# A two-layer transformer kernel: loops written out, GpSimd's scaling held back, one VectorE product in front of a copy

## The chip, the cores and the metric

The kernel runs on one core of one Trainium2 chip. The metric is the device time of one execution in microseconds; the profile of one execution stands beside it. Engines are named as in the profile: PE (TensorE's matmuls) and PEld (its weight loads), DVE (VectorE), ACT (ScalarE), POOL (GpSimd), SP (SyncE, which issues every DMA here).

## The reference, cut to what matters

Four sequences of 1024 rows of 128 numbers go through two blocks, all in fp32.

```python
# layer 0
h = layernorm(x) * (1 + ca) + sa
x = x + ga * retention(h, Wq, Wk, Wv, Wg, Wo)        # 4 heads, a state carried from chunk to chunk
h = layernorm(x) * (1 + cb) + sb
x = x + gb * experts(h, ...)                         # 16 small experts per 16-wide slice, the best two weighted
# layer 1
h = layernorm(x) * (1 + ca) + sa
q, k, v = ... per head                               # 16 heads of width 64
p = softmax(causal(q @ k.T))
x = x + ga * sum over heads of W @ (p @ v)
h = layernorm(x) * (1 + cb) + sb
gate, up = fp4(h) @ fp4(w_gate).T, fp4(h) @ fp4(w_up).T       # 352 columns each
x = x + gb * (fp4(silu(gate) * up) @ fp4(w_down).T)           # fp4: scaled by blocks of 16, rounded
```

## The kernel before

The program is written by hand, engine by engine; every order on an engine is the order of its code, and engines meet only at counted semaphores. `b` is one of four sequences (batches). There are four stages in time: retention (`retention_batches`, until about 245 us of the span), routing of the experts (until about 376), the experts themselves (`chunk`, eight of them, until about 690), and attention with the last feed-forward (until the end).

Before, most stages run their batches in a hardware loop (`eng.Fori`): the loop's variable lies in a register, so the numbers that waits compare against are worked out by register instructions. The first and the last turn of a stage mostly stand outside the loop and have constants in their waits.

In attention the four batches are already written out. Within a batch the 16 heads are taken in eight pairs (`pair`). Pair 0 and pair 7 stand alone with constants; pairs 1 to 6 are three turns of a loop whose body is two pairs (`pairs_of_batch`, L579). A pair has eight steps, one for each tile of 128 rows. The order in one step:

- PE: the scores of the step's tile for both heads (`scores_of`, L1376), which wait for DVE's maximum of the step before; then, for the step before, the transposes of the probabilities (`turn_probs`, L1416), around the product with the values of two steps before (`values_of`, L1392). In steps 0 to 2 two projections of the next pair follow each (`project_next`, L1341 and L1344: q and k of half 0, of half 1, then v of both halves).
- DVE: the masked row maximum of both heads (`masked_max`, L1791), its half of the copies of transposed probabilities (`take_turned`, L539), its copies of projections (`take_projection`, L559: number 5, the second half of v, comes in step 2).
- ACT: the exponentials (L989), the other copies (L537, L557).

From batch 1 on, each pair also does one tile of 128 rows of the *previous* batch's feed-forward (`tile`), with one PSUM bank (`FFN_BANK`) used again and again: step 0 PE turns the rows, step 1 `gate_tile` on PE (L1484) and tanh on ACT (L1039), step 2 `gate_tile` on DVE (L1858: gate times its sigmoid, read from the bank), then `up_tile` on PE (L1488), which overwrites the bank and so waits for it; step 3 `hidden_tile` on DVE (L1864 and the scale, L465 to L467); step 4 `quantise_magic` on DVE (L472, L474, L475, 352 columns); step 5 `quantise_hidden_tile`; steps 6 and 7 the quantising of the next tile's rows and the update of x.

The softmax's division is done late. After pair n the inverses of its denominators are turned by PE and copied by ACT in pair n + 1, SP stores them and spreads them over the partitions (`spread_inverses`, into the single buffer `scale_y`, a part of `mod_rows`), and POOL multiplies the pair's part of yT by them (`scale_values`, L805, four instructions). The next pair's inverses go into `scale_y` only when POOL has finished; the sum over heads (L1529) at the end of the batch reads yT.

Of the kernel before, what the change touches and what calls it, by code (L numbers as in the profile page):

```python
# [48 lines left out]
ONE = 1  # L49
# [22 lines left out]
def block_model_kernel(nc, io, out):  # L72
    ctx = ExitStack()
    with ctx:
# [499 lines left out]
        def pairs_of_batch(eng, b, pair):  # L574

            pair(AP * b, 0, 0, False, 0, None)
            with eng.Fori(0, AP // 2 - 1) as i:  # L579
                pair(AP * b + 2 * i + 1, 2 * i + 1, 1, True, i + 1, 2 * i)  # L580
                pair(AP * b + 2 * i + 2, 2 * i + 2, 0, True, i + 1, 2 * i + 1)
            pair(AP * b + AP - 1, AP - 1, 1, True, None, AP - 2)


        @block.sync
        def _(sp):
# [62 lines left out]
            widen(0, 0)  # L649
            with sp.Fori(1, B - 1) as b:  # L650
                store_weights(b)
                spread_parts(b + 1)
# [6 lines left out]
            widen(1, 1)  # L659
            with sp.Fori(1, B) as b:  # L660
                for c2 in range(2):

                    sp.wait_ge(e["comb"], ONE + 2 * b + c2 - 1)
                    widen(c2, 2 * b + c2)
# [35 lines left out]
            attention_transfers(0)  # L700
            with sp.Fori(1, B) as b:
                attention_transfers(b)
                sp.wait_ge(h["x"], ONE + TB * b)
                sp.dma_start(out[ds(b - 1, 1), :, :].rearrange("o (t p) d -> p (o t) d", p=P),
                             x[:, ds(TB * (b - 1), TB), :]).then_inc(x_stored, 16)
# [15 lines left out]
        def retention_batches(eng, retention):  # L721
            with eng.Fori(0, B - 1) as b:
                retention(b, b + 1)
            retention(B - 1, None)
# [3 lines left out]
        def _(pool):  # L728
# [55 lines left out]

            with pool.Fori(0, B) as b:
                rstd_of_batch(pool, 1, b)

            with pool.Fori(0, B) as b:
                weigh_groups(pool, b)

            with pool.Fori(0, B) as b:
                rstd_of_batch(pool, 2, b)
# [4 lines left out]
            def scale_values(b):  # L797

                for p in range(AP):
                    pool.wait_ge(a["bc"], ONE + 32 * (AP * b + p + 1))  # L800
                    for part in range(4):
                        cols = slice(part * GW // 2, (part + 1) * GW // 2)
                        if part % 2 == 0:
                            pool.wait_ge(a["y"], ONE + 2 * (AP * b + p) + part // 2 + 1)
                        pool.tensor_tensor(yT[:, p, cols], yT[:, p, cols], scale_y[:, cols], ALU.mult).then_inc(a["scaled"], 1)  # L805
# [24 lines left out]
            feed_rows(0)  # L830
            with pool.Fori(1, B - 1) as b:
                scale_values(b)
                rstd_of_batch(pool, 3, b)
                feed_rows(b)
# [11 lines left out]
        def _(act):  # L846
# [84 lines left out]
            vectors(0)  # L931
            with act.Fori(0, B - 1) as b:
                vectors(b + 1)
                routing(b)
# [17 lines left out]

            with act.Fori(0, GH) as j:
                gelu_group(0, j)
            with act.Fori(1, NG * B) as c:
                for j in range(2):
                    gelu_group(c, j)
                gelu_group(c, 2, (0, 1))
                take_sums(c - 1)
                gelu_group(c, 2, (2, 3))  # L960
                with act.Fori(3, GH) as j:
                    gelu_group(c, j)
# [135 lines left out]
        def _(pe):  # L1098
# [127 lines left out]
            logits(0)  # L1226
            with pe.Fori(0, B - 1) as b:
                vectors(b + 1)
                logits(b + 1)
                turn_weights(b)  # L1230
# [73 lines left out]
            def chunk(c, c2, first=False, last=False):  # L1304
# [4 lines left out]
                else:  # L1309
# [3 lines left out]
                    head_group(GH * c + 3, after_half=lambda half: project_sums(c - 1, (2 * half, 2 * half + 1)))  # L1313
                with pe.Fori(4, GH - last) as j:
                    head_group(GH * c + j)
# [5 lines left out]
            chunk(1, 1)  # L1321
            with pe.Fori(1, B - 1) as b:
                chunk(2 * b, 0)
                chunk(2 * b + 1, 1)
# [280 lines left out]
        def _(dve):  # L1605
# [129 lines left out]
            split_vectors(0)  # L1735
            with dve.Fori(0, B - 1) as b:
                for g in range(NG):
                    norm_group(dve, 1, e, b + 1, g)
                route_groups(dve, b)
                split_vectors(b + 1)  # L1740
# [13 lines left out]
            def chunk(b, c2, before):  # L1754
# [8 lines left out]
                apart(dve)  # L1763
                with dve.Fori(4, GH) as j:
                    weighted(c, c2, j)

            chunk(0, 0, None)
            chunk(0, 1, (0, 0))
            with dve.Fori(1, B) as b:
                chunk(b, 0, (b - 1, 1))  # L1770
# [9 lines left out]
            def attention_batch(b, first, next_b):  # L1780
# [21 lines left out]
                def pair(n, p, parity, prev, next_turn, tile):  # L1802
                    for step in range(TB):
# [7 lines left out]
                        if not first and not prev and step < NG:  # L1811
                            apart(dve)
                            measure_group(dve, a, NG * (b - 1) + step, b - 1, step)
                        if next_turn is not None:
                            for m in AHEAD.get(step, ()):
# [6 lines left out]
                        if tile is not None and not first:  # L1822
                            m = TB * (b - 1) + tile
                            if step == 2:
                                gate_tile(m)
                            if step == 3:
# [261 lines left out]
```

## Time and profile before

| | |
|---|---|
| time, median of 3 runs | 2076.51 us (2076.23 to 2082.06) |
| profiled execution | 2080.88 us |
| its span, first to last instruction | 2079.1 us |
| PE busy in the span | 1853.7 us |
| DVE busy | 1299.5 us |
| ACT busy | 1072.8 us |
| POOL busy | 285.2 us |
| from 690.00 to 2079.00 us (attention and last feed-forward) | 1389.00 us, PE busy 1302.75 |

Times in rows are microseconds from the start of the span. The profiled execution's time is 1.8 us above its span; the median of the runs is 4.4 us below it. PE's busy time is that of matmuls with modelled ends: where a matmul is shown longer than its work, a wait can lie under it.

### The profile page before, as it was taken

The numbers are of one execution on the slowest core, as the hardware profiler recorded it, in microseconds if no ns is written. First come the engines' busy times: TensorE is split into PE (matmuls) and PEld (weight loads), VectorE is DVE, ScalarE is ACT, GpSimd is POOL, SyncE is SP. The second block draws the span as 40 slices with busy tenths as digits, with TensorE's granted clock in tenths as the row PEclk, the third lists the DMA queues.
The fourth block names the chain that finished last, engine by engine and source line by source line (L and its number), as shares of the span: only waits on it lengthen the run. The fifth ranks groups of instructions, "written<-read, shape, count | busy, mean of one in ns | idle before, by whom it ended". The sixth has DMA issues, their size and how long they took to land.

```text
span 2079.1 us, 41510 instructions
## 1 busy us (share of the span) xinstructions
PE 1853.7 (89%) x13137; PEld 1121.3 (54%) x13137; DVE 1299.5 (63%) x3168; ACT 1072.8 (52%) x2212; POOL 285.2 (14%) x341
## 2 busy tenths in 40 slices
PE   6888742799999899999999999999999999999975
PEld 3555421122222366666766666766666676666664
DVE  5777698234334455555766767567667656676668
ACT  2333211778888466665455555355555545555521
POOL 2444522100000001010201001020001020010010
PEclk9999865899999999999999999999999999999986
DMA  3000069979986101011001001010010000100100
GB/s 110 1 0 0 5 114 159 115 90 112 111 102 71 33 16 29 14 28 25 5 16 29 14 15 29 13 28 15 14 26 16 15 25 16 26 18 15 29 11 21
DMA packets 79144, 79.58 MB, mean 38 GB/s; under 512 B 5944, under 2 KB 59708, under 8 KB 78893
## 3 DMA queue, kind: packets, MB, share of 16 engines
q1 hardware_dynamic: 79021, 78.09, 23.5%
q8 instruction: 59, 0.97, 0.2%
q14 instruction: 64, 0.52, 0.1%
HBM read 70.06 MB, written 7.60 MB: 37 GB/s over the span
## 4 chain that ended last, share of the span: by engine, by line
PE 70%; issue 12%; DVE 9%; ACT 3%; DMA 2%; POOL 2%; SPq 1%; DVEq 0%; ACTq 0%; POOLq 0%; PEldq 0%
PE banks L1376 16%; PE banks L1416 15%; PE banks L1392 13%; PE banks L1341 5%; PE banks L1251 5%; PE banks L1260 5%; PE banks L1344 3%; PE banks L1529 3%; ACT arena L945 2%; DMA parts_dram<-arena 1%; PE banks L1283 1%; PE banks L1488 1%; POOL arena L781 1%; DVE arena L539 1%; PE banks L1484 1%
## 5 line engine op out<-in xcount | busy, mean ns | idle before, releaser
L1791 DVE CUSTOM_DVE_ANT_0 arena<-banks,mod_rows 128x640 f32<-128x640 f32 (+7 forms) x512 | 369.6, 755 | 185.9 <-PE banks L1376 141.0
L989 ACT ACTIVATE arena<-arena 128x640 f32<-128x640 f32 (+7 forms) x512 | 392.6, 770 | 102.4 <-DVE arena L1791 100.0
L1376 PE MATMUL banks<-arena 64*128 64x512 f32 (+3 forms) x1536 | 358.9, 520 | 8.6 <-DVE arena L1791 7.3
L1416 PE MATMUL banks<-const,arena 128*128 128x128 f32 x2304 | 365.0, 286 | 1.8 <-ACT arena L989 0.9
L1416 PEld LDWEIGHTS banks<-const,arena 128*128 128x128 f32 x2304 | 247.0, 141 | 159.8 <-issue 144.3
L537 ACT ACTIVATE arena<-banks 128x512 f32<-128x512 f32 (+3 forms) x384 | 174.5, 489 | 284.2 <-PE banks L1416 284.2
L1392 PE MATMUL banks<-arena 128*64 128x128 f32 x4608 | 311.4, 280 | 3.3 <-DVE arena L539 3.1
L945 ACT ACTIVATE arena<-banks 128x1024 f32<-128x1024 f32 x256 | 248.2, 1021 | 53.8 <-PE banks L1251 50.6
L1392 PEld LDWEIGHTS banks<-arena 128*64 128x64 f32 x4608 | 249.5, 138 | 45.6 <-issue 43.1
L539 DVE COPY arena<-banks 128x512 f32<-128x512 f32 (+3 forms) x384 | 201.8, 553 | 98.8 <-PE banks L1416 95.4
L805 POOL TENSOR_TENSOR arena<-arena,mod_rows 128x256 f32<-128x256 f32 x128 | 96.3, 783 | 1113.1 <-DMA mod_rows<-inv_dram 1113.1
L1376 PEld LDWEIGHTS banks<-arena 64*128 64x128 f32 x1536 | 164.6, 186 | 145.7 <-issue 101.7
L1747 DVE SCALAR_TENSOR_TENSOR arena<-banks,const,arena 128x512 f32 (+1 forms) x128 | 95.8, 750 | 202.0 <-PE banks L1260 199.7
L1251 PE MATMUL banks<-arena 99*128 (+1 forms) x512 | 145.8, 387 | 6.3 <-PEq L1241 1.7
L1260 PE MATMUL banks<-arena 128*32 128x512 f32 x1024 | 137.2, 608 | 0.5 <-ACT arena L945 0.5
L559 DVE COPY arena<-banks 128x512 f32<-128x512 f32 x96 | 66.0, 688 | 110.1 <-PE banks L1341 71.3
L1341 PE MATMUL banks<-arena 128*128 128x512 f32 x256 | 123.3, 607 | 3.3 <-issue 2.2
L1251 PEld LDWEIGHTS banks<-arena 99*128 99x128 bf16 x512 | 34.0, 98 | 151.7 <-ACT arena L945 80.2
L989 ACT ACTIVATION_READ_ACCUMULATOR arena<-arena 128x1 f32 x512 | 97.2, 190 | 0.0
L557 ACT ACTIVATE arena<-banks 128x512 f32<-128x512 f32 x96 | 56.5, 588 | 46.0 <-PE banks L1341 41.3
L1222 PE MATMUL banks<-const,arena 128*128 128x128 f32 x32 | 8.7, 434 | 67.4 <-POOL arena L447 67.4
L1341 PEld LDWEIGHTS banks<-arena 128*128 128x128 f32 x256 | 46.4, 200 | 39.0 <-issue 35.8
(199 smaller groups left out, 2017.0 us busy)
## 6 DMA issues: line engine op xcount, KB each, us to landing
arena<-wT_dram SPq DMA_DIRECT2D x128, 256.0 KB, 18.2
mod_rows<-inv_dram SPq DMA_DIRECT2D x64, 256.0 KB, 4.2
arena<-in_qkv SPq DMA_DIRECT2D x34, 192.0 KB, 4.1
arena<-parts_dram SPq DMA_DIRECT2D x48, 128.0 KB, 5.5
parts_dram<-arena SPq DMA_DIRECT2D x8, 384.0 KB, 8.6
x<-in_x SPq DMA_DIRECT2D x4, 512.0 KB, 8.8
wT_dram<-arena SPq DMA_DIRECT2D x8, 256.0 KB, 4.6
arena<-in_r_const SPq DMA_DIRECT2D x1, 1536.0 KB, 6.7
```

The source lines that it names most:

```text
L537: eng.activation(to, frm, ACT.Copy).then_inc(a["t0_sb"], 1)
L539: eng.tensor_copy(to, frm).then_inc(a["t1_sb"], 1)
L805: pool.tensor_tensor(yT[:, p, cols], yT[:, p, cols], scale_y[:, cols], ALU.mult).then_inc(a["scaled"], 1)
L945: act.activation(hidden[:, u, :], banks[:, 2 * (u % 2):2 * (u % 2) + 2, :].rearrange("p n t -> p (n t)"), ACT.Gelu).then_inc(e["gelu"], 1)
L989: act.activation(row, row, ACT.Exp, bias=neg_max[:, u:u + 1], scale=-1.0, accum_out=denom[:, parity, u:u + 1]).then_inc(a["exp"], 1)
L1251: last = pe.matmul(bank(2 * (u % 2) + n), w1_stack[0:KST, pair * P:(pair + 1) * P], stack_flat[0:KST, ds(cj, 1), :].rearrange("k o t -> k ...
L1260: last = pe.matmul(bank(4 + half)[32 * n:32 * n + 32, :], w2_pairs[:, 4 * half + n, :], hidden[:, 2 * half + n // 2, n % 2 * GW:(n % 2 + 1 ...
L1341: last = pe.matmul(bank(to), w_qkv[:, parity, which, :], hT[:, g, :], start=True, stop=True)
L1376: last = pe.matmul(bank(2 * hh + at // GW)[:, 0:w], q_pair[head, parity, i * P:(i + 1) * P], k_pair[head, parity, at:at + w], start=True, ...
L1392: last = pe.matmul(bank(6)[hh * AD:(hh + 1) * AD, i % GT * P:(i % GT + 1) * P], v_pair[:, parity, kk, hh * AD:(hh + 1) * AD], probsT[:, 2 ...
L1416: last = pe.transpose(bank(turn_bank(i, hh, q))[:, kk % GT * P:(kk % GT + 1) * P], probs[:, 2 * (i % 2) + hh, kk * P:(kk + 1) * P], ident)
L1791: dve.tensor_tensor_reduce(out=probs[:, 2 * (step % 2) + hh, 0:w], in0=banks[:, 2 * hh:2 * hh + 2, :].rearrange("p n t -> p (n t)")[:, 0:w ...
```

## The change

Every `Fori` loop of every engine is written out by the generating program, so that each engine's code is straight and each wait compares with a constant. The order of the work in it is the same, but for two edits: POOL's scaling of pairs 0 to 5 of a batch also waits until DVE has done the first maximum of the pair after next, and in step 2 of a pair DVE's `gate_tile` stands in front of the copy of the projection.

```diff
@@ pairs_of_batch
             pair(AP * b, 0, 0, False, 0, None)
-            with eng.Fori(0, AP // 2 - 1) as i:
-                pair(AP * b + 2 * i + 1, 2 * i + 1, 1, True, i + 1, 2 * i)
-                pair(AP * b + 2 * i + 2, 2 * i + 2, 0, True, i + 1, 2 * i + 1)
-            pair(AP * b + AP - 1, AP - 1, 1, True, None, AP - 2)
+            for p in range(1, AP):
+                pair(AP * b + p, p, p % 2, True, (p + 1) // 2 if p + 1 < AP else None, p - 1)
@@ retention_batches, on PE, DVE, ACT and POOL
-            with eng.Fori(0, B - 1) as b:
+            for b in range(0, B - 1):
                 retention(b, b + 1)
...
@@ PE, chunk: the same in ACT's gelu loops, DVE's weighted loop, SP's and POOL's batch loops
-                with pe.Fori(4, GH - last) as j:
+                for j in range(4, GH - last):
                     head_group(GH * c + j)
...
@@ POOL, scale_values
                 for p in range(AP):
                     pool.wait_ge(a["bc"], ONE + 32 * (AP * b + p + 1))
+                    if p < AP - 2:
+
+                        pool.wait_ge(a["max"], ONE + 2 * TB * (AP * b + p + 2) + 1)
                     for part in range(4):
@@ DVE, pair
+                        if tile is not None and not first and step == 2:
+                            gate_tile(TB * (b - 1) + tile)
                         if next_turn is not None:
                             for m in AHEAD.get(step, ()):
...
                         if tile is not None and not first:
                             m = TB * (b - 1) + tile
-                            if step == 2:
-                                gate_tile(m)
                             if step == 3:
```

## Rows read from the trace of the kernel before

**Rows 1.** Windows (span columns): pairs 1-6 of batches 1, 2, 3; one pair.

```profile
core 0: us, PE busy (x) PEld busy (x) DVE busy (x) ACT busy (x) POOL busy (x), PEclk, DMA share, GB/s
1033.46:1276.81 243.35, 233.57 (x1819) 157.06 (x1819) 166.57 (x420) 134.77 (x325) 18.90 (x24) 0.99 0.08 19
1377.03:1614.95 237.92, 230.40 (x1819) 155.18 (x1819) 166.26 (x420) 134.96 (x325) 18.97 (x24) 1.00 0.08 19
1715.29:1955.59 240.30, 231.28 (x1820) 156.14 (x1819) 165.57 (x420) 134.45 (x325) 18.71 (x24) 1.00 0.08 19
...
1416.46:1456.15 39.69, 38.44 (x304) 25.88 (x304) 27.77 (x71) 22.46 (x55) 3.09 (x4) 1.00 0.09 20
```

**Rows 2.** Waits of the whole span: us in total, times, longest.

```profile
PE banks L1488 <- DVE arena L1858: 24.7, 21, 1.2
```

**Rows 3.** Timeline of PE in step 2 of a batch 2 pair.

```profile
1469.34 1.95 PE L1344 MATMUL banks<-arena 128*128 128x128 f32 x16
1472.50 0.86 PE L1488 MATMUL banks<-arena 128*128 128x352 f32 x2 [1.21 <-DVE arena L1858]
```

**Rows 4.** Timeline of DVE in the same step.

```profile
1471.33 0.69 DVE L559 COPY arena<-banks 128x512 f32<-128x512 f32 x1 [1.27 <-PE banks L1344]
1471.94 0.51 DVE L1858 SCALAR_TENSOR_TENSOR arena<-arena,banks 128x352 f32<-128x352 f32 x1
```

**Rows 5.** Timeline of ACT in the same step: the tanh.

```profile
1467.67 0.46 ACT L1039 ACTIVATE arena<-banks 128x352 f32<-128x352 f32 x1 [0.93 <-PE banks L1484]
```

**Rows 6.** Timeline of POOL: the scaling, in step 4 of that pair.

```profile
1480.80 3.30 POOL L805 TENSOR_TENSOR arena<-arena,mod_rows 128x256 f32<-128x256 f32 x4 [36.40 <-DMA mod_rows<-inv_dram]
```

**Rows 7.** Timeline of DVE, step 4: that pair; then pair 7, batch 3.

```profile
1481.29 0.75 DVE L474 TENSOR_SCALAR arena<-arena 128x352 uint32<-128x352 uint32 x1
...
1975.14 0.34 DVE L474 TENSOR_SCALAR arena<-arena 128x352 uint32<-128x352 uint32 x1
1975.52 0.83 DVE L475 TENSOR_SCALAR arena<-arena 128x352 f32<-128x352 f32 x1
```

**Rows 8.** Timeline of PE: scores of steps 4 and 7, that pair.

```profile
1476.00 1.51 PE L1376 MATMUL banks<-arena 64*128 64x512 f32 x8
...
1489.96 1.99 PE L1376 MATMUL banks<-arena 64*128 64x512 f32 x8
```

**Rows 9.** Timeline of PE, pair 7 of batch 3: scores, steps 4, 6, 7.

```profile
1970.09 1.45 PE L1376 MATMUL banks<-arena 64*128 64x512 f32 x8
...
1978.03 2.20 PE L1376 MATMUL banks<-arena 64*128 64x512 f32 x8
...
1983.35 1.99 PE L1376 MATMUL banks<-arena 64*128 64x512 f32 x8
```

**Rows 10.** Timeline of PE, a pair of batch 0: scores, step 6.

```profile
797.02 1.78 PE L1376 MATMUL banks<-arena 64*128 64x512 f32 x8
```

**Rows 11.** Timeline of DVE, step 4: first maximum, that pair; then pair 7.

```profile
1478.64 0.82 DVE L1791 CUSTOM_DVE_ANT_0 arena<-banks,mod_rows 128x640 f32<-128x640 f32 x1 [0.36 <-DVE arena L467]
...
1972.50 0.82 DVE L1791 CUSTOM_DVE_ANT_0 arena<-banks,mod_rows 128x640 f32<-128x640 f32 x1 [0.22 <-DVE arena L467]
```

**Rows 12.** Timeline of DVE: first maximum after the jump back, batches 1, 2.

```profile
1119.54 0.29 DVE L1791 CUSTOM_DVE_ANT_0 arena<-banks,mod_rows 128x128 f32<-128x128 f32 x1 [3.16 <-issue]
...
1459.81 0.29 DVE L1791 CUSTOM_DVE_ANT_0 arena<-banks,mod_rows 128x128 f32<-128x128 f32 x1 [0.51 <-issue]
```

**Rows 13.** DMA queues from 1416.46 to 1456.15: packets, MB, share.

```profile
q8 instruction: 2, 0.03, 0.3%
q14 instruction: 2, 0.02, 0.2%
```

**Rows 14.** Windows: retention of batch 2 (loop) and batch 3 (constants).

```profile
139.90:192.70 52.80, 46.11 (x209) 30.13 (x209) 37.35 (x107) 17.73 (x42) 24.91 (x33) 0.95 0.00 0
192.70:244.70 52.00, 45.97 (x212) 30.22 (x211) 35.58 (x101) 17.73 (x42) 23.92 (x33) 0.96 0.00 1
```

**Rows 15.** Timeline of ACT in the experts' first chunk.

```profile
403.23 3.90 ACT L945 ACTIVATE arena<-banks 128x1024 f32<-128x1024 f32 x4 [0.35 <-PE banks L1251]
```

More of the change, by code:

```diff
@@ L649, in _ @@
             widen(0, 0)
-            with sp.Fori(1, B - 1) as b:
+            for b in range(1, B - 1):
                 store_weights(b)
@@ L659, in _ @@
             widen(1, 1)
-            with sp.Fori(1, B) as b:
+            for b in range(1, B):
                 for c2 in range(2):
@@ L700, in _ @@
             attention_transfers(0)
-            with sp.Fori(1, B) as b:
+            for b in range(1, B):
                 attention_transfers(b)
@@ L783, in _ @@
             retention_batches(pool, retention)
-            with pool.Fori(0, B) as b:
+            for b in range(0, B):
                 rstd_of_batch(pool, 1, b)
-            with pool.Fori(0, B) as b:
+            for b in range(0, B):
                 weigh_groups(pool, b)
-            with pool.Fori(0, B) as b:
+            for b in range(0, B):
                 rstd_of_batch(pool, 2, b)
@@ L830, in _ @@
             feed_rows(0)
-            with pool.Fori(1, B - 1) as b:
+            for b in range(1, B - 1):
                 scale_values(b)
@@ L931, in _ @@
             vectors(0)
-            with act.Fori(0, B - 1) as b:
+            for b in range(0, B - 1):
                 vectors(b + 1)
@@ L951, in take_sums @@
                 act.activation(combT, bank(6), ACT.Copy).then_inc(e["combT"], 1)
-            with act.Fori(0, GH) as j:
+            for j in range(0, GH):
                 gelu_group(0, j)
-            with act.Fori(1, NG * B) as c:
+            for c in range(1, NG * B):
                 for j in range(2):
@@ L960, in _ @@
                 gelu_group(c, 2, (2, 3))
-                with act.Fori(3, GH) as j:
+                for j in range(3, GH):
                     gelu_group(c, j)
@@ L1226, in _ @@
             logits(0)
-            with pe.Fori(0, B - 1) as b:
+            for b in range(0, B - 1):
                 vectors(b + 1)
@@ L1321, in _ @@
             chunk(1, 1)
-            with pe.Fori(1, B - 1) as b:
+            for b in range(1, B - 1):
                 chunk(2 * b, 0)
@@ L1735, in _ @@
             split_vectors(0)
-            with dve.Fori(0, B - 1) as b:
+            for b in range(0, B - 1):
                 for g in range(NG):
@@ L1763, in chunk @@
                 apart(dve)
-                with dve.Fori(4, GH) as j:
+                for j in range(4, GH):
                     weighted(c, c2, j)
@@ L1768, in _ @@
             chunk(0, 1, (0, 0))
-            with dve.Fori(1, B) as b:
+            for b in range(1, B):
                 chunk(b, 0, (b - 1, 1))
```

## The prediction

> **What bounds the kernel now.** I read the windows by stage first. Two thirds of the span are attention, and there PE is busy in all but about 1.25 us of a pair's 39.69 us [rows 1]. So a change pays only if PE comes to its next matmul sooner. The waits then show one stall of PE that comes in almost every pair: 24.7 us in 21 waits, none longer than 1.2 us, all for DVE's product L1858 [rows 2]. The timelines of PE, DVE and ACT in one step 2 show how it arises. PE ends the last projection at 1471.29 (1469.34 + 1.95) and could go on with L1488, but starts it at 1472.50 [rows 3]. DVE had been idle for 1.27 us, waiting for that same projection; it then copies it (0.69 us) and only after that does L1858 (0.51 us) [rows 4]. The tanh that L1858 needs ended at 1468.13 (1467.67 + 0.46) [rows 5].
>
> A second loss hides under PE's modelled ends. From step 4 to step 7 PE's scores wait for DVE's maxima, and DVE has no pause: behind its chain of small instructions each maximum follows at once. In the middle of that chain L474 takes 0.75 us in a loop pair and 0.34 us in pair 7 of batch 3 [rows 7]; what differs is POOL, whose scaling starts at 1480.80 and runs for 3.30 us, over the slow one [rows 6]. In pair 7 it meets only L475, which then takes 0.83 us.
>
> **The gated product in front of the copy.** DVE's idle 1.27 us hold the 0.51 us of L1858, the tanh is there over 2 us earlier, and the copy still starts when the projection ends. PE therefore goes from the projection straight to L1488: 1.21 us less in a pair [rows 3]. What follows keeps its distance: DVE's next work, the maximum of step 3, waits for scores that PE issues behind L1488, so DVE ends the copy in time. This holds for pairs 1 to 6 of batches 1 to 3, 18 pairs, 21.8 us. The other 3 of the 21 waits (24.7 - 21.8 = 2.9 us) are those of pair 7, which has no projection and whose order does not change; they stay. No DMA hangs on L1858. Bounds: nothing, if another wait takes its place, and 21.8.
>
> **GpSimd's scaling two pairs on.** Its cover is step 0 of a pair, where DVE has maxima, copies from PSUM and one small reciprocal, and no TENSOR_SCALAR of 352 columns. Behind POOL's wait stand only its own four instructions and later pairs'; SP waits for them before it spreads the next inverses, but those come in step 3, and from the start of that pair to its step 4 go 1476.00 - 1456.15 = 19.85 us [rows 1, 8] against 3.30 us of scaling [rows 6], so neither SP's queue nor the load of weights behind it is held. Pairs 6 and 7 are scaled as before, so the sum over heads starts no later.
>
> What it is worth can be read by comparing steps 4 to 6. A loop pair takes 1489.96 - 1476.00 = 13.96 us for them [rows 8]; pair 7 of batch 3, with constants in its waits and with one of the two collisions, takes 1983.35 - 1970.09 = 13.26 us [rows 9]. That is 0.70 us for half of this edit and for the constants together. The second collision costs DVE another 0.83 - 0.34 = 0.49 us [rows 7], but PE can use only part of it: the scores of step 6 take 2.20 us there [rows 9] and 1.78 us where DVE is well ahead [rows 10]. I take 0.30 us of those 0.42. So 1.00 us a pair, 18.0 us over 18 pairs. Bounds: 0.3 us a pair, if only the constants help (5 us), and 1.12 us (20 us).
>
> By the Trainium skill, "SBUF — State Buffer", section "Who interferes with whom", a VectorE instruction in a two-port mode, or one with two inputs in SBUF, blocks against a GpSimd instruction reading SBUF, the second one for the first one's whole length. The first half agrees with 0.75 against 0.34 us. The second half speaks against any new place in which DVE adds two SBUF tensors; in step 0 it has none, so by the rule the sum is the same.
>
> **The loops written out.** Three effects, all in code order.
>
> (a) Waits on constants. Behind a chain, a maximum starts 0.36 us later in a loop pair and 0.22 us later in pair 7 [rows 11]. DVE runs without pause there, so this counts, but it is already in the 0.70 us.
>
> (b) The jumps back. In attention each batch jumps twice. In batch 1 the first maximum after the jump comes 3.16 us late, in batch 2 0.51 us [rows 12]. The six pairs of batch 2 take 237.92 us, those of batches 1 and 3 243.35 and 240.30 [rows 1]. The jumps thus cost 5.4 + 2.4 = 7.8 us, and they go. I don't add this by itself: the sum is 243.35 + 237.92 + 240.30 = 721.6 us before, against 18 pairs of 39.69 - 1.21 - 1.00 = 37.48 us, 674.6 us. That is 47.0 us less.
>
> (c) The other stages. A retention batch in the loop takes 52.8 us, the last one with constants 52.0, with a little less work in it [rows 14]. Between 0 and 0.8 us I take 0.5 for each of three: 1.5 us. In the experts ACT idles 0.35 us once per four activations (4.25 us) [rows 15]; 64 such groups bound this by 22 us. Most of it is PE's own work; the nearest row for a register in a wait is 0.14 us [rows 11], on another engine, which would be 9 us. In the first half of seven of the eight chunks PE also adds up the chunk before and has more to do than ACT, and ACT's next wait is computed while it is busy, so I take 2 us. Routing waits for transfers: 0.
>
> Against this stands code that must now be fetched while it runs. The trace prices it: the pair from 1416.46 to 1456.15 is run for the first time, its code arriving in two blocks on q8 and two on q14 [rows 13], and it takes the same 39.69 us [rows 1]. So 0.
>
> By the Trainium skill, "Runtime: NRT & Kernel Launch", section "Instruction fetch mechanics", fetching is sequential and hidden, and a taken branch out of the two resident blocks stalls. The trace agrees for batch 1 (3.16 us), less for batch 2 (0.51 us). By the rule straight code costs nothing, as in the sum.
>
> **Sum.** 47.0 + 1.5 + 2 = 50.5 us. The profiled execution would come to 2080.9 - 50.5 = 2030 us, and the median, 4.4 us below it, from 2076.5 to 2026 us.
>
> **The rivals.**
>
> 1. *The scaling's new place brings nothing to PE*, since ACT or the transposes set steps 5 and 6. For it: PE's ends are modelled, so I infer the wait and don't see it. Against it: pair 7. Only the constants stay, 0.3 us a pair: 18 x 0.7 = 12.6 us less gain, 2039 us.
>
> 2. *The moved product only moves the wait.* DVE's copy or PE's transpose L1360 could be late next. Against it: the 1.27 us of idle. Without its gain: 21.8 us more, 2048 us.
>
> 3. *Straight code starves an engine: slower.* The place is DVE or ACT at a block's border, when a block is asked for too late. The price is that of a missed block, 3.16 - 0.51 = 2.65 us [rows 12]. It decides from 50.5 / 2.65 = 19 such stalls on PE's path; with one in each of attention's 32 pairs (85 us) the time would be 2111 us. For it: the experts' code, fetched once per loop before, would now be fetched eight times over beside the spreading of the weights. Against it: rows 13, and that a fast stretch with DVE and PE both loading is there to see.
>
> 4. *The experts gain their 9 us or more*, since the chain ACT to PE and back closes once per group: 2026 - 8 = 2018 us.
>
> **Chances.** Forecast (2020 to 2034) 0.66; rival 1 0.13; rival 2 0.06; rival 3 0.06, of which 0.04 end slower; rival 4 0.09. The range takes in rivals 1 and 4 and leaves out 2 and 3: 2015 to 2041 us. A difference of 0.3% (6 us) is about what a measurement of this kernel can tell from no change. Faster 0.95, same 0.01, slower 0.04.
>
> **What the profile after should show.** PE's wait for L1858 falls from 24.7 to about 3 us in 3 waits. L474 and L475 take 0.34 us each in pairs 1 to 6, and POOL's L805 starts within step 0. All 18 pairs take the same 37.5 us, none with an idle of 3 us by "issue" on DVE. The window from 690 us on is about 47 us shorter. The prediction is wrong if steps 4 to 6 still take over 13.2 us (rival 1), if PE waits in step 2 for anything (rival 2), or if DVE or ACT show idle time by "issue" at regular distances (rival 3).

## The result and the profile after

The changed kernel takes 2015.37 us (median of 4 runs, 2013.74 to 2015.94) against 2076.37 us before (median of 4, 2073.90 to 2082.06). The ratio is 0.9701, 95% interval [0.9681, 0.9722]. The forecast was 2026 us: right in direction, but 10.6 us too small a gain, and below the 2020 to 2034 us that it gave for itself. The profiled execution went from 2080.88 to 2015.48 us, its span from 2079.1 to 2013.4 us.

The windows of the changed kernel, pairs 1 to 6 of batches 1, 2 and 3 and one pair, answer to [rows 1]:

```profile
1024.94:1247.66 222.72, 222.59 (x1820) 151.28 (x1819) 161.94 (x420) 135.42 (x325) 13.93 (x20) 1.00 0.09 21
1348.22:1570.94 222.72, 222.59 (x1820) 151.29 (x1819) 161.84 (x420) 135.30 (x325) 13.93 (x20) 1.00 0.10 21
1667.69:1890.39 222.70, 222.58 (x1819) 151.27 (x1818) 161.83 (x420) 135.29 (x325) 13.93 (x20) 1.00 0.10 21
1422.57:1459.66 37.09, 37.09 (x305) 25.21 (x304) 26.95 (x71) 22.51 (x55) 2.79 (x4) 1.00 0.09 21
```

The three windows are now equal, 668.1 us together against 721.6, and a pair takes 37.09 us against 39.69. 674.6 and 37.48 had been forecast.

PE in step 2 of that pair (timeline; answers to [rows 3]) has no idle time in front of L1489:

```profile
1435.76 1.95 PE L1345 MATMUL banks<-arena 128*128 128x128 f32 x16
1437.55 0.76 PE L1489 MATMUL banks<-arena 128*128 128x352 f32 x2
1438.14 0.27 PE L1361 MATMUL banks<-const,arena 128*16 128x128 f32 x1
```

L1489 starts 1.79 us after L1345 did; before, 3.16 us. The waits of the whole span (answers to [rows 2]) keep the three of pair 7 that the forecast left:

```profile
PE banks L1489 <- DVE arena L1859: 2.9, 3, 1.0
```

DVE's and POOL's timelines of the same pair (answer to [rows 6, 7, 11]): the scaling runs in step 0, the two small operations of step 4 (L474, L475) take 0.34 us each, and the maximum starts 0.21 us after the chain in front of it:

```profile
1425.89 2.79 POOL L806 TENSOR_TENSOR arena<-arena,mod_rows 128x256 f32<-128x256 f32 x4 [34.31 <-issue]
...
1443.35 0.82 DVE L1792 CUSTOM_DVE_ANT_0 arena<-banks,mod_rows 128x640 f32<-128x640 f32 x1 [0.21 <-DVE arena L467]
...
1445.99 0.34 DVE L474 TENSOR_SCALAR arena<-arena 128x352 uint32<-128x352 uint32 x1
1446.37 0.34 DVE L475 TENSOR_SCALAR arena<-arena 128x352 f32<-128x352 f32 x1
```

PE's scores of steps 4, 6 and 7 (answer to [rows 8 to 10]) lie 1453.77 - 1440.95 = 12.82 us apart from first to last; before it was 13.96 us:

```profile
1440.95 1.45 PE L1377 MATMUL banks<-arena 64*128 64x512 f32 x8
...
1448.88 1.78 PE L1377 MATMUL banks<-arena 64*128 64x512 f32 x8
1453.77 1.99 PE L1377 MATMUL banks<-arena 64*128 64x512 f32 x8
```

The gain of the profiled execution by place, from the start of the first thing in each stage in both traces: up to the first score of attention 7.7 us (708.92 to 701.17; of it 1.7 up to the experts' first activation, 5.2 in the experts, the other 0.9 between them and attention), batch 0 of attention 0.8 (its first seven pairs lose their registers too), the eighteen pairs 53.4, pair 7 of batches 1 and 2 together 3.3 (71.77 + 71.89 - 72.11 - 68.30); 0.5 is spread over the remaining pairs. The 3.3 us are not shown to be the change's doing: there PE ran at half clock in both pairs 7 before and in one after (below).

### The profile page after: what moved, and what is told of

Same layout as the page of the kernel before. It is cut to its first block, busy times and chain, and to the rows that moved or that the text cites. A ratio compares the mean times of both kernels' runs of the same rounds, so it can differ in the third digit from the quotient of the medians.

```text
span 2013.4 us, 36339 instructions
## 1 busy us (share of the span) xinstructions
PE 1819.3 (90%) x13137; PEld 1104.8 (55%) x13137; DVE 1286.5 (64%) x3168; ACT 1074.7 (53%) x2212; POOL 280.4 (14%) x341
## 4 chain that ended last, share of the span: by engine, by line
PE 72%; issue 11%; DVE 7%; POOL 4%; ACT 3%; DMA 2%; SPq 1%; POOLq 0%; DVEq 0%; PEldq 0%; ACTq 0%
PE banks L1417 16%; PE banks L1377 16%; PE banks L1393 14%; PE banks L1342 6%; PE banks L1252 5%; PE banks L1261 4%; PE banks L1345 3%; PE banks L1530 3%; ACT arena L946 2%; DMA parts_dram<-arena 2%; PE banks L1284 1%; POOL arena L779 1%; PE banks L1500 1%; PE banks L1489 1%; PE banks L1485 1%
## 5 line engine op out<-in xcount | busy, mean ns | idle before, releaser
L1377 PE MATMUL banks<-arena 64*128 64x512 f32 (+3 forms) x1536 | 338.6, 519 | 5.8 <-DVE arena L1792 5.1
L806 POOL TENSOR_TENSOR arena<-arena,mod_rows 128x256 f32<-128x256 f32 x128 | 90.2, 738 | 1061.0 <-issue 672.1
L1377 PEld LDWEIGHTS banks<-arena 64*128 64x128 f32 x1536 | 151.4, 185 | 134.3 <-issue 99.4
L1748 DVE SCALAR_TENSOR_TENSOR arena<-banks,const,arena 128x512 f32<-128x512 f32 x128 | 95.8, 749 | 198.8 <-PE banks L1261 198.4
L1252 PE MATMUL banks<-arena 99*128 99x512 bf16 x512 | 142.0, 387 | 4.8 <-PEq L1242 1.9
## 6 DMA issues: line engine op xcount, KB each, us to landing
arena<-wT_dram SPq DMA_DIRECT2D x128, 256.0 KB, 18.8
```

Source lines behind the costliest of these rows:

```text
L1252: last = pe.matmul(bank(2 * (u % 2) + n), w1_stack[0:KST, pair * P:(pair + 1) * P], stack_flat[0:KST, ds(cj, 1), :].rearrange("k o t -> k ...
L1377: last = pe.matmul(bank(2 * hh + at // GW)[:, 0:w], q_pair[head, parity, i * P:(i + 1) * P], k_pair[head, parity, at:at + w], start=True, ...
L1748: dve.scalar_tensor_tensor(out=slot, in0=bank(4 + half), scalar=cst("b2")[:, half:half + 1], in1=slot, op0=ALU.add, op1=ALU.mult).then_inc ...
```

## The experiments

A common measure is used below: the sum of the three windows of pairs 1 to 6, in each kernel's own profile. It is 721.6 us before and 668.1 us after. Each ratio is to runs of the kernel before that were taken on the same chip as the kernel beside it.

**Each part alone.** Three kernels. The first is the changed kernel with both moved pieces put back, so that only the loops are gone:

```diff
-                    if p < AP - 2:
-
-                        pool.wait_ge(a["max"], ONE + 2 * TB * (AP * b + p + 2) + 1)
...
-                        if tile is not None and not first and step == 2:
-                            gate_tile(TB * (b - 1) + tile)
...
+                            if step == 2:
+                                gate_tile(m)
```

> Only the loops are written out; the gated product stands behind the copy again and the scaling waits for nothing new. Theory A (the terms of the comparison add up): the jumps back are gone (7 us), the stages ahead of attention gain 7.7 us as in the changed kernel, and constants in the waits give 0.2 to 0.3 us a pair (4 to 5 us): 2076 - 19 = 2057 us, a pair at about 39.4 us, the experts 5.2 us shorter. Rival B (the straight code is what the forecast undervalued, in the pairs too, 0.7 us a pair or more from constants): 2049 us or less, a pair below 39.0 us.

The second is the kernel before with only the gated product moved, the third the kernel before with only POOL's wait added.

> The kernel before with the gated product in front of the copy and nothing else. Theory A (PE loses more in step 2 than the idle time that its rows show, because the matmuls on both sides no longer overlap): a pair takes 1.48 us less, 39.70 to 38.22, and the time falls by 18 x 1.48 = 26.6 us to 2050 us. Rival B (only the idle time shown, 1.21 us; the other 0.27 us come from the scaling's or the constants' side): 38.49 us a pair, 21.8 us less, 2054.6 us. The clearest number is step 2's own length: 4.44 or 4.71 us.

> The kernel before with GpSimd's new wait and nothing else, so loops and registers stay. Theory A: steps 4 to 6 lose 0.85 to 0.95 of the 1.13 us, VectorE's two small operations take 0.34 us each, 16 us less: 2060 us. Rival B (the constants give most of the 1.13 us): steps 4 to 6 shorter by 0.6 us or less, 2066 us or more.

| | median us | ratio to before, 95% | three windows | a steady pair |
|---|---|---|---|---|
| before | 2077.95 (8 runs) | | 721.6 | 39.70 |
| loops only | 2063.30 | 0.9927 [0.9904, 0.9950] | 714.3 | 39.38 to 39.96 |
| product only | 2049.47 | 0.9868 [0.9849, 0.9887] | 696.9 | 38.22 |
| scaling only | 2064.84 | 0.9950 [0.9931, 0.9968] | 707.8 | 38.95 |
| changed kernel (against its own runs of before) | 2015.37 | 0.9701 [0.9681, 0.9722] | 668.1 | 37.09 |

*Product only.* PE's step 2 in it (timeline) is the changed kernel's to within 0.01 us, loops or not:

```profile
1457.35 1.95 PE L1344 MATMUL banks<-arena 128*128 128x128 f32 x16
1459.13 0.76 PE L1488 MATMUL banks<-arena 128*128 128x352 f32 x2
1459.72 0.27 PE L1360 MATMUL banks<-const,arena 128*16 128x128 f32 x1
```

A steady pair and its step 2 both fall by 1.48 us (39.70 to 38.22 and 5.92 to 4.44), which is 26.6 us for 18 pairs. The three windows fall by 24.7 us only, because the jumps back cost 9.0 us in this profile (696.9 - 18 x 38.22) and 7.0 before. The trace called the stall 1.21 us. The rest is overlap in the rows: with no stall the second matmul group starts 1.78 us after the first did although that is shown with 1.95, and the transpose follows it 0.59 us later although it is shown with 0.76. With the stall, in the kernel before, the second group started 3.16 us after the first [rows 3] and the transpose 0.70 us after the second:

```profile
1473.20 0.27 PE L1360 MATMUL banks<-const,arena 128*16 128x128 f32 x1
```

That is 1.37 + 0.11 = 1.48 us more. The ends of matmuls are modelled, so the rows do not show whether the matmuls overlap or the ends are shown too late; either way the idle time in front of L1488 is less than the stall costs. Theory A holds in its number.

*Scaling only.* DVE (timeline, step 4) has both operations at their short time, while the registers keep the maximum at 0.37 us:

```profile
1469.93 0.82 DVE L1794 CUSTOM_DVE_ANT_0 arena<-banks,mod_rows 128x640 f32<-128x640 f32 x1 [0.37 <-DVE arena L467]
...
1472.57 0.34 DVE L474 TENSOR_SCALAR arena<-arena 128x352 uint32<-128x352 uint32 x1
1472.95 0.35 DVE L475 TENSOR_SCALAR arena<-arena 128x352 f32<-128x352 f32 x1
```

Steps 4 to 6 fall from 13.96 to 13.15 us; step 7 gets 0.06 longer. So the scaling is worth 0.75 us a pair. The 0.81 us of steps 4 to 6 are just below theory A's 0.85 to 0.95 and well above the 0.6 of rival B, which falls, though the median of 2064.8 lies nearer to its number: all that stands before attention was 1.7 us longer in this profile, with the same code in it.

*Loops only.* Neither theory had this, and the median of 2063.3 is slower than both numbers (2057 and 2049). The pairs differ among themselves by half a microsecond, and on average they are no faster than a steady pair before, 39.70 us: 714.3 / 18 = 39.68. Of the windows' 7.3 us the jumps alone account for 7.0. The constants do work (the maximum starts after 0.21 us), but in the long pairs POOL now meets a third operation of DVE. First a short pair, then a long one (timelines of DVE and POOL):

```profile
1168.12 0.52 DVE L472 SCALAR_TENSOR_TENSOR arena<-arena 128x352 f32<-128x352 f32 x1
1168.67 0.75 DVE L474 TENSOR_SCALAR arena<-arena 128x352 uint32<-128x352 uint32 x1
...
1168.31 3.17 POOL L803 TENSOR_TENSOR arena<-arena,mod_rows 128x256 f32<-128x256 f32 x4 [36.91 <-DMA mod_rows<-inv_dram]
...
1207.52 1.00 DVE L472 SCALAR_TENSOR_TENSOR arena<-arena 128x352 f32<-128x352 f32 x1
1208.56 0.76 DVE L474 TENSOR_SCALAR arena<-arena 128x352 uint32<-128x352 uint32 x1
...
1207.41 3.27 POOL L803 TENSOR_TENSOR arena<-arena,mod_rows 128x256 f32<-128x256 f32 x4 [35.93 <-DMA mod_rows<-inv_dram]
```

POOL's start hangs on a transfer. Where it starts 0.19 us after L472, L472 takes 0.52 us; where it starts 0.11 us ahead of it, 1.00 us. So the three parts alone give 7.3 + 24.7 + 13.8 = 45.8 us of the windows, and together 53.4.

**Loops and product, scaling at its old place.** The changed kernel without POOL's new wait.

> The changed kernel without GpSimd's new wait: loops written out and the gated product in front of the copy, the scaling at its old place. Theory A (while the scaling's collisions stand, the constants bring next to nothing, as in the kernel with only the loops written out; the rest adds up): that kernel's six-pair windows less 1.55 us a pair, 228 to 229.5 us each, 2035 us. Rival B (the constants bring their 0.38 us a pair whatever the scaling does): 226.5 us a window, 2028 us.

2033.31 us, ratio 0.9797 [0.9781, 0.9813], windows 229.2, 228.6 and 228.9 us. Theory A holds: until the scaling is moved, the constants' share is eaten. Moving it is worth 686.6 - 668.1 = 18.5 us here and 13.8 us in the looped kernel.

**What is it about the loops?** In the first kernel attention's loop over pairs is kept on every engine, all else is the changed kernel; in the second it is kept on DVE alone. The second's edit in the code that all engines share (DVE alone calls it with `loop=True`):

```diff
+            if loop:
+                with eng.Fori(0, AP // 2 - 1) as i:
+                    pair(AP * b + 2 * i + 1, 2 * i + 1, 1, True, i + 1, 2 * i)
+                    pair(AP * b + 2 * i + 2, 2 * i + 2, 0, True, i + 1, 2 * i + 1)
...
```

> The changed kernel with attention's loop over pairs kept, all else written out. The difference to the changed kernel is the jumps back and the registers in the pairs' waits. Theory A: 7 us for jumps and 0.2 us a pair for registers (4 us): 2026 us, plus up to 3.6 us if the half clock comes back in pair 7 of batch 2: 2026 to 2030. Rival B (the jumps cost nothing by themselves once the pairs have slack elsewhere): 2019 to 2021 us.

> The changed kernel with VectorE's loop over pairs kept, all other engines written out. With the loop kept on every engine the pairs after a jump were 1.6 to 5.8 us longer (15.6 us in four pairs) and the others 0.38 us. Theory A (VectorE's instruction stream is what stalls and what pays for registers): about the same as with every engine's loop, a pair at 37.4 us, three or four pairs longer by 1.5 to 5.8 us: 2027 to 2033 us. Rival B (TensorE's or ScalarE's jumps and registers): pairs at 37.1 us, 2015 to 2018 us.

| | median us | ratio, 95% | three windows | a steady pair |
|---|---|---|---|---|
| loop kept on all engines | 2032.57 | 0.9788 [0.9768, 0.9808] | 690.9 | 37.47 |
| loop kept on DVE alone | 2035.70 | 0.9807 [0.9791, 0.9824] | 688.2 | 37.47 |

A steady pair here is the second one in the loop's body, which has no jump in front of it. Both kernels have the same 37.47 us for it, so the registers that cost attention something are DVE's, 0.38 us a pair. The rest, 690.9 - 18 x 37.47 = 16.4 us and 688.2 - 674.5 = 13.7 us, falls nearly all in four pairs that follow a jump, two each in batches 1 and 2 (15.6 and 12.8 us). The first maxima after a jump on DVE, in the kernel whose DVE alone loops, and that pair's window beside the pair before it:

```profile
1107.39 0.29 DVE L1796 CUSTOM_DVE_ANT_0 arena<-banks,mod_rows 128x128 f32<-128x128 f32 x1 [3.19 <-issue]
1107.61 0.08 DVE L1796 DVE_READ_ACCUMULATOR2_ANT arena<- 128x1 f32 x1
1109.59 0.29 DVE L1796 CUSTOM_DVE_ANT_0 arena<-banks,mod_rows 128x128 f32<-128x128 f32 x1 [1.90 <-issue]
```
```profile
1101.07:1143.01 41.94, 39.79 (x305) 27.29 (x304) 26.77 (x71) 22.44 (x55) 2.77 (x4) 0.96 0.09 19
1063.61:1101.07 37.46, 37.43 (x304) 25.80 (x303) 27.04 (x71) 22.53 (x55) 2.78 (x4) 1.00 0.09 21
```

Two stalls in a row, where [rows 12] had one; behind them PE's granted clock goes to its lower level for a while (0.96 on average in that pair). In batch 3 of both kernels the pairs after a jump take 37.46 to 37.47 us, the time of a steady pair. Theory A of the second text holds; in the first, A's mechanism holds and its 7 us was half of what the jumps cost here.

What DVE waits for after a jump is its code. In the kernel before, the DMA queues from 1114 to 1120 us, around the stall of 3.16 us, show

```profile
q14 instruction: 3, 0.02, 1.6%
```

and nothing from 1458 to 1464, where the first maximum came 0.51 us late. This holds throughout: six of the 14 kernels loop over pairs on DVE and jump back 36 times in batches 1 to 3. For the 24 stalls of 2.97 to 3.27 us and the 4 second ones of 1.90 to 2.17 us, a packet of code starts on q14 inside each, or up to 0.1 us ahead of it; beside the 12 idle times of 0.51 or 0.52 us there is none. Nor is the place of the stalls chance. The four kernels with the old code around the loop (before, product only, scaling only, and the next section's) stall at both jumps of batches 1 and 3 and at none of batch 2; the two of this section stall twice at both jumps of batch 1, once at those of batch 2 and never in batch 3, whether the other engines loop or not. So which jumps stall is fixed with DVE's program (they cost 7 us before and 14 to 16 here); no run moves the code alone to show what in it decides. That q14 brings DVE's code fits as well: with nothing but DVE's loop kept it has 80 packets in place of the changed kernel's 69, while q8 stays at 108. By the Trainium skill, "Runtime: NRT & Kernel Launch", section "Instruction fetch mechanics", a taken branch out of the resident pages stalls; that agrees.

**The experts.** The kernel before with ACT's loops over the experts' activations written out and nothing else.

```diff
-            with act.Fori(0, GH) as j:
+            for j in range(0, GH):
...
-            with act.Fori(1, NG * B) as c:
+            for c in range(1, NG * B):
...
-                with act.Fori(3, GH) as j:
+                for j in range(3, GH):
```

> The kernel before with nothing but ScalarE's loops over the experts' activations written out; TensorE keeps its loops. Theory A (a register in ScalarE's wait is what costs 0.08 us per group of four activations): chunks 1 to 6 take 38.20 us each, not 38.88, the experts 5.2 us less in all, 2072 us. Rival B (it is TensorE's registers): chunks of 38.88 us, no change.

One of ACT's groups of four activations (timeline of that kernel; answers to [rows 15]) and the window of chunk 2, of this kernel and then of the kernel before:

```profile
406.84 3.91 ACT L945 ACTIVATE arena<-banks 128x1024 f32<-128x1024 f32 x4 [0.26 <-PE banks L1251]
```
```profile
449.21:487.41 38.20, 37.88 (x234) 9.05 (x234) 14.72 (x28) 31.51 (x33) 1.85 (x2) 1.00 0.92 109
```
```profile
450.61:489.49 38.88, 38.44 (x235) 9.02 (x234) 14.73 (x28) 31.60 (x33) 1.85 (x2) 1.00 0.92 108
```

38.20 us is the changed kernel's chunk too, and from the first activation of the experts to the last it is 306.50 us before, 301.35 here and 301.32 in the changed kernel. So with PE's loops still there, ACT's are the whole of the experts' 5.2 us, and rival B falls. In the first chunk each group takes 4.17 us for 4.25; in the later ones the groups lose between nothing and 0.15 us, 0.68 over the eight. Writing the loops out takes away the registers in ACT's waits and ACT's jumps together, so that it is the register, as theory A says, is likely but not shown. The time of the kernel, 2073.08 us, ratio 0.9984 [0.9972, 0.9996], shows the same sign at the edge of what can be told.

**Is it the meeting of POOL and DVE, or the place?** The changed kernel with the scaling of pairs 0 to 4 held back to step 5, into DVE's three operations L480 to L482 with two inputs in SBUF.

```diff
-                    if p < AP - 2:
-
+                    if p < AP - 3:
+                        pool.wait_ge(a["max"], ONE + 2 * TB * (AP * b + p + 2) + 12)
+                    elif p < AP - 2:
                         pool.wait_ge(a["max"], ONE + 2 * TB * (AP * b + p + 2) + 1)
```

> The changed kernel with GpSimd's scaling of pairs 0 to 4 held back further, until both maxima of step 5 of the second pair after it. There it meets VectorE's three additions and products with two inputs in SBUF and, in step 6, a reduction. Theory A (it is the meeting of the two engines that costs, and it costs wherever VectorE works from SBUF): the three operations take longer than 0.52 us each, by up to the 2.8 us of the scaling, and steps 5 to 7 grow by 0.5 us a pair or more, 15 pairs, so 2023 us or more. Rival B (only the one-input operations in their fast form lose): these three keep 0.51 to 0.53 us, 2015 to 2018 us.

2031.91 us, ratio 0.9776 [0.9746, 0.9807]. DVE and POOL (timelines of one pair):

```profile
1166.01 1.02 DVE L480 TENSOR_TENSOR arena<-arena 128x352 f32<-128x352 f32 x1
1167.06 0.94 DVE L481 TENSOR_TENSOR arena<-arena 128x352 f32<-128x352 f32 x1
1168.04 0.94 DVE L482 TENSOR_TENSOR arena<-arena 128x352 f32<-128x352 f32 x1
...
1165.23 3.36 POOL L807 TENSOR_TENSOR arena<-arena,mod_rows 128x256 f32<-128x256 f32 x4 [34.97 <-issue]
```

The three take 0.52 us each in the changed kernel. A pair takes 38.34 us in place of 37.09, 15 x 1.25 = 18.8 us, and the windows grow by 18.7: theory A holds. By the Trainium skill, "SBUF — State Buffer", section "Who interferes with whom", an operation of DVE with two SBUF inputs contends with a GpSimd operation that reads SBUF; the 0.94 to 1.02 us agree. So what the edit gains is not any later place, but one where DVE has neither these operations nor L474 and L475 of 352 columns.

**Pair 7.** In the changed kernel POOL's scaling of pair 6 runs beside DVE's normalisation of the next batch's rows (L327). Two edits were tried here, the scaling behind that normalisation, and the gated product ahead of the maxima of step 2:

```diff
+                    if p == AP - 2 and b + 1 < B:
+                        pool.wait_ge(a["xn"], ONE + TB * (b + 2))
```
```diff
+                        if tile is not None and not first and step == 2 and next_turn is None:
+                            gate_tile(TB * (b - 1) + tile)
                         for hh in range(2):
                             masked_max(n, step, hh, prev)
...
```

> The changed kernel with GpSimd's scaling of pair 6 held back until VectorE has normalised the next batch's rows. Before, the four normalising operations take 2.47 us beside it and 1.11 us without it, VectorE is late with the maximum of step 5, TensorE idles for 1.9 us and, in one of the two batches of the profile, runs at half clock behind it. Theory A (the collision makes both the idle time and the clock drop): 1.4 to 2 us less in pair 7 of batches 1 and 2, and the drop of 3.2 us gone in both: 2015 less 6 us, 2009 us, and times closer together. Rival B (the drop comes from elsewhere, or the sum over heads behind the scaling comes later): 2012 to 2016 us, with a half clock still in some pair 7.

> The changed kernel with the gated product of pair 7 alone put in front of the maxima of step 2, where the tanh ends 1.3 us before TensorE could use the product. The wait of 0.97 us stands in three pairs. Theory A: 0.97 us and the lost overlap go, as in the other pairs, less what the later maxima cost: 2 to 3 us less, 2012 to 2013 us. Rival B (the maxima that now come later hold TensorE as long): no change.

*Scaling.* 2011.04 us, ratio 0.9677 [0.9650, 0.9703]. PE's scores of step 6 in pair 7 of batch 1, first in the changed kernel, then in this one:

```profile
1273.12 4.02 PE L1377 MATMUL banks<-arena 64*128 64x512 f32 x8 [1.94 <-DVE arena L1792]
```
```profile
1275.04 2.65 PE L1379 MATMUL banks<-arena 64*128 64x512 f32 x8 [0.84 <-DVE arena L1794]
```

The same eight matmuls take 4.02 or 2.65 us. In the changed kernel, over these matmuls and what follows them, the granted clock is 0.58 on average (window):

```profile
1273.12:1279.85 6.73, 6.73 (x26) 3.89 (x28) 5.21 (x11) 4.04 (x8) 0.00 (x0) 0.58 0.00 0
```

Over all 14 profiles there are 28 pairs 7 of batches 1 and 2. In 7 of them step 5 (from its scores to those of step 6) took under 5.8 us, and none shows the half clock behind it; in 21 it took over 6.0 us, and 11 of those do, for about 3.2 us each (one for less). So in these places the drop came only behind a long step 5, but a long one does not settle it: what decides among the 21 is open. With the edit step 5 took 5.56 us both times, and all five executions ran at the same mean clock, 0.952. Step 5 itself gains 0.5 and 1.1 us in the two batches, not the 1.4 to 2 expected; DVE's L474 and L475 now meet the scaling (0.75 us each). The drop is the larger part: the two pairs 7 together take 4.8 us less. The 4.3 us between the medians fits, though the intervals overlap.

*Product.* 2011.84 us, ratio 0.9678 [0.9645, 0.9710]. Step 2 falls from 3.89 to 2.66 us in all three pairs 7: 1.23 us for a stall that the rows give as 0.97, the same 0.26 to 0.27 us on top a second time. The time's interval overlaps the changed kernel's, so it is the step's length that shows this.

**The next product.** VectorE's product of step 3 (L1865) at the end of step 2, where DVE still waits 1.17 us for scores.

```diff
+                            if step == 2:
+                                dve.wait_ge(a["inv_sb"], ONE + n)
+                                hidden_product(m)
                             if step == 3:
-                                dve.wait_ge(a["inv_sb"], ONE + n)
-                                hidden_tile(m)
+                                hidden_scale(m)
...
```

> The changed kernel with VectorE's next product (the hidden tile) at the end of step 2 in place of step 3. Theory A (VectorE has idle time at the end of step 2 and its maxima of steps 4 and 5 then come earlier, for which TensorE waits in step 5, 4.58 us against 3.91 in batch 0): up to 0.5 us a pair, 9 us less, 2006 us. Rival B (the product waits for TensorE's up projection, so that the maximum of step 3 comes late and TensorE waits there): step 3 longer than 3.36 us by as much as step 5 gains, 2013 to 2020 us.

2005.12 us, ratio 0.9651 [0.9635, 0.9667]. DVE, from the copy of step 2 to the maximum of step 3, and PE's scores of steps 4 to 7 (timelines):

```profile
1432.30 0.69 DVE L559 COPY arena<-banks 128x512 f32<-128x512 f32 x1 [0.98 <-PE banks L1345]
1433.23 0.52 DVE L1868 SCALAR_TENSOR_TENSOR arena<-arena,banks 128x352 f32<-128x352 f32 x1 [0.24 <-ACT arena L1019]
1434.16 0.69 DVE L1792 CUSTOM_DVE_ANT_0 arena<-banks,mod_rows 128x512 f32<-128x512 f32 x1 [0.41 <-PE banks L1377]
```
```profile
1435.42 1.45 PE L1377 MATMUL banks<-arena 64*128 64x512 f32 x8
1438.78 1.67 PE L1377 MATMUL banks<-arena 64*128 64x512 f32 x8
1442.80 1.85 PE L1377 MATMUL banks<-arena 64*128 64x512 f32 x8
1447.76 1.99 PE L1377 MATMUL banks<-arena 64*128 64x512 f32 x8
```

The maximum of step 3 is not late (0.41 us of idle is left before it). The scores of step 4 to step 5 stay 3.36 us apart, step 5 falls from 4.58 to 4.02 us and step 6 grows by 0.07. A pair takes 36.60 us, 0.49 less: theory A.

**All three together.**

> The changed kernel with the product of step 3 in step 2, pair 6's scaling behind the normalisation and pair 7's gated product ahead of its maxima. If the three add up: 10 us from the first as measured, 4 to 6 from the second, 2 to 3 from the third: 1997 to 2000 us. If they overlap in pair 7: 2001 to 2004 us.

1996.92 us (5 runs, 1995.59 to 1999.34), ratio to before 0.9612 [0.9586, 0.9638]. They add up. Each six-pair window takes 219.8 us, and pairs 7 of batches 1 and 2 take 66.0 us each, against 72.1 and 68.3 in the changed kernel.

## Why the prediction was right in kind and too small

The step that failed first is the price of the product's stall. The forecast took the idle time of [rows 3], 1.21 us, for all that the stall cost PE and even for the upper bound; it cost 1.48 us. Behind it come two terms for loops outside attention that were taken too small (experts, and the retention stage by itself), steps 4 to 6, and two effects that the sum did not have. The mechanisms of both edits were right.

The span gained 65.7 us in the pair of profiles where 50.5 were forecast. The missing 15.2 us are 6.4 in the windows, 3.2 in the experts, 3.3 in pair 7, 0.8 in batch 0 of attention and 1.5 in places too small to be told from scatter. By the medians 10.6 us are missing: the profiled run before lay 4.5 us above its median and the one after 0.1.

- **The gated product.** The stall went, the copy was still in time, pair 7's three waits stayed: all as written. The size was wrong: 1.21 us a pair were taken from the idle time of [rows 3], and it was 1.48. This is the largest term of the sum and its largest error, 4.9 us; the product alone shows it, and pair 7's stall (0.97 shown, 1.23 gained) shows it again. The upper bound given, 21.8 us, was no bound: it took the idle time for the whole of a stall's cost, which modelled ends do not allow.
- **Steps 4 to 6.** 1.00 us a pair was forecast, 1.13 measured, 2.3 us over 18 pairs. The split was guessed with one collision in 0.70 us. The runs give 0.81 for both collisions in the looped kernel and leave 0.32 for DVE's constants. The forecast held back 0.12 of the second collision's 0.42 us on PE's side; nothing was held back. That the two do not simply add was not foreseen.
- **The jumps.** 7.8 us, from [rows 12] and windows; by the steady pair 721.6 - 18 x 39.70 = 7.0. Right for this kernel, though the price depends on the kernel: 14 to 16 us with the same loop in the kernels that kept it. The 5.4 us were batch 1's stalls against batch 2's 0.51 us, where no code had to be fetched.
- **Sum of the windows.** 47.0 forecast, 53.4 measured.
- **Retention.** 1.5 us forecast, and the stage ended 1.6 us earlier (244.29 to 242.68); that this agrees is luck. The stage began its work later in the profile after, and the stage itself got 3.2 us shorter, 1.1 a batch where 0.8 had been the most that the forecast allowed. From the first L884 to the end of the last L781 (L885 and L779 after), in the windows of the kernel before and of the changed one:

```profile
46.28:244.29 198.01, 172.80 (x797) 113.91 (x795) 140.40 (x396) 66.36 (x158) 92.09 (x122) 0.96 0.00 0
47.89:242.68 194.79, 171.19 (x797) 112.55 (x795) 140.72 (x396) 66.44 (x158) 92.14 (x122) 0.96 0.00 1
```

  All 14 profiles agree: 197.7 to 198.2 us in the four with the loop, 194.7 to 195.1 in the ten without. What scatters is the start of this work, 45.70 to 48.11 us, with the same code in front of it or not. [Rows 14] compared a batch in the loop with the last one, whose work is less. Which engine's loop costs the 1.1 us, no run here separates.
- **Routing.** 0 forecast. From the end of retention to the experts' first activation it is 131.8 us in both profiles, and 130.6 to 134.6 in all.
- **Experts.** 2 us forecast, 5.2 measured. ACT's groups got 0.68 us a chunk shorter. The forecast took those beside PE's extra work for covered; of the first four groups of a later chunk one is (5.65 us in both kernels), the other three gave up 0.07 to 0.15 us each. The 9 us that DVE's 0.14 us would have given were too many.
- **Not in the sum.** Batch 0 of attention, whose loop has registers as well (0.8 us), and PE's half clock in pair 7 (3.3 us in this pair of profiles).
- **Straight code** costs nothing to fetch, as said: 108 packets on q8 and 69 on q14 against 59 and 64, and not one idle time of DVE or ACT of over 0.4 us by "issue" in attention.

The rivals: that the scaling brings nothing, that the wait only moves, and that straight code starves an engine are all refuted. The fourth, that the experts gain 9 us or more, is refuted in its size: 5.2 us lies between it and the term it competed with (and its 2018 us takes 8 for 9 - 2 = 7). What it had right is that ACT's loss comes back in nearly every group; the run that changed ACT's loops and nothing else shows that the loss is ACT's own.

## What to carry to other kernels

Price a stall of a pipelined engine from start to start, in a step that has it against one that hasn't, and not by the idle time in front of the late instruction: here that was 1.48 for 1.21 us and 1.23 for 0.97. DVE and POOL, whose work from SBUF slowed each other here (0.34 to 0.75 us on DVE, 2.79 to 3.30 on POOL), are best kept apart by a wait that ties one to a place in the other's program; a transfer that happens to end at the right moment is no tie, and any speed-up elsewhere shifts it (the constants alone brought nothing on average for that reason). Then look for short work of the same engine that could stand in an idle time shortly before a chain that has none: one product moved by a step gave another 0.49 us in each of 18 pairs. And measure a stage's gain from its own first instruction: its end moves with everything before it, as retention's did.

## What the runs showed of the hardware that was not expected

- Registers in the values of DVE's waits cost 0.38 us over a pair. ACT's loops over the experts cost 0.08 us per group of four activations in the first chunk and 0.68 us over the eight groups of a later one.
- A jump back on DVE cost 0.51 us of idle time, one stall of 2.97 to 3.27 us, or that and a second one of 1.90 to 2.17 us, for the same loop in the same kernel, by batch. A packet of code came with each stall and with none of the 0.51 us, and the pattern was the same in the kernels with the same loop code on DVE.
- In pair 7 of batches 1 and 2, PE's granted clock fell to its lower level (0.50 of full speed, 1.2 of 2.4 GHz) only behind a step 5 of over 6.0 us, in 11 of 21 such cases, and for about 3.2 us of lost time. Elsewhere in attention it also stood at that level behind some of the jumps' stalls, as from 1110.21 us on in the kernel whose DVE alone loops.
- Loops written out took 2.6 to 3.5 us off a retention stage of 197.7 to 198.2 us, by ten profiles against four, while its start scattered by 2.4 us.
